# Cross attention with a gate, group by group: a new order of the splits in the first group

## The chip, the cores and the metric

The kernel runs on one core of a Trainium2 chip. The metric is the device time of one execution in microseconds (us), lower is better. The matmul engine is TensorE (PE in the rows; PEld is its loading of weights), VectorE is DVE, ScalarE is ACT, GpSimd is POOL, and SyncE (SP) issues nearly all DMAs.

## What is computed

For each of 32 batches there are 128 rows `x` of 512 numbers and a memory of 128 rows of 256. The reference does, per batch (`d` is 512):

```python
memory_proj = einsum('bme,de->bmd', memory, W_mem)
scores = einsum('bnd,bmd->bnm', hidden_states, memory_proj) / sqrt(D)
attn = softmax(scores, axis=-1)
memory_context = einsum('bnm,bmd->bnd', attn, memory_proj)
gate = sigmoid(einsum('bnf,df->bnd', concat(hidden_states, memory_context), W_gate) + b_gate)
fused = hidden_states + gate * memory_context
return fused * rsqrt(mean(square(fused), axis=-1) + EPS) * norm_w
```

## The kernel before

The work goes in 8 groups of 4 batches (0 to 3). Each matmul operand is split in two parts: a "hi" part (a rounding cast to fp32r, nearly always on ScalarE) and a "lo" part (operand minus hi, a subtraction on VectorE). A product is then three matmuls: hi by hi, hi by lo, lo by hi (`product`, L750). `W_mem` is folded: q = x W_mem gives the scores against the raw memory, and the context is a = attention times raw memory, multiplied by `wt` (W_mem) or by `wa` (W_mem folded with the gate's weights).

For a group g the steps and their names are: x transposed is loaded as one piece (`xt_raw`) and split in four quarters, one for each batch (`split_xt`: `xt_hi`, `xt_lo`); PE makes q (`stage_q`, L764), which is split (`split_q`); PE makes scores (`stage_scores`, L808); softmax follows on VectorE (`softmax_bias`, `normalise`) and ScalarE (`softmax`); the attention is transposed, in 32 by 32 blocks on VectorE (`transpose_blocks`, L537) and then by a DMA out to DRAM and four back (`swap_blocks`, L186), and these exchanged weights are split (`split_at`: `at`); the memory is split (`split_m`: `m_hi`, `m_lo`); PE makes a (`stage_a`, L831), whose halves are added on VectorE (`sum_a`, L550) and split (`split_a`).

Then, for each batch b, PE makes the gate's input (`gate_x` from x, `gate_a` from a) and the context. VectorE adds the bias (`add_bias`, L563), ScalarE takes the tanh in place (`tanh`, L349), VectorE multiplies by the context (`weigh`, L570) and adds x (`fuse`, L577), ScalarE squares and sums (`square`, L343), GpSimd takes the root (`root`), and VectorE scales (`finish`, L585), after which SP stores. The two `row` buffers alternate between batches, so `add_bias` of batch 2 waits until `finish` of batch 0 is done, and batch 3 until that of batch 1.

Everything is ordered by hand: each engine runs one list in program order and waits on semaphores. The lists are software pipelined. While PE does the gates of group g, the other engines prepare group g+1, and the x of group g+2 is split. On PE the order within a group is (`slots`, L885): gate_x of batch 0, `stage_q` of group g+1, gate_a and context of batch 0, `stage_scores` of g+1, then batches 1, 2, 3, then `stage_a` of g+1. The list of the first group (group 0) is written out by itself: `first_slots` on VectorE (L621) and L442 to L455 on ScalarE. From group 1 on both engines use `slots`.

In these lists stand four quarters of the x of group 2, `split_xt(2, 0, b)`. Before the change quarters 0 to 2 are split in the first group and quarter 3 in `slots(1, ...)`. Each cast of a quarter waits for the load and for the gate of the same batch, since the buffer is that of group 0. PE waits for all this at two places around the change. Here is what `stage_a` and `stage_q` wait for (L833, L903, L769 and L770):

```python
pe.wait_ge(m_lo_done, g + 1)        # L903, ahead of stage_a(g + 1)
pe.wait_ge(at_lo_done, g + 1)       # L833, stage_a
pe.wait_ge(xt_lo_done, GB * g)      # L769, stage_q
pe.wait_ge(a_sum_done, GB * g - 2)  # L770, stage_q
```

So `stage_q(2)`, which follows gate_x of batch 0 of group 1, waits for all four lo quarters of group 2 and for the second `sum_a` of group 1 (its q takes the PSUM banks 0 and 1 that hold a). On VectorE `sum_a(1, 0)`, quarter 3 and `sum_a(1, 1)` come right after `weigh(0, 3)`, the end of `first_slots`.

Of the kernel before, what the change touches and what calls it, by code (L numbers as in the profile page):

```python
# [26 lines left out]
def gated_cross_attention(nc, x, x_t, head, mem, mem_t, w_mem_t, w_gate_t, b_gate, norm_w, out):  # L27
# [19 lines left out]
    with ctx:  # L47
# [242 lines left out]
        def _(act):  # L290
            def hi(dst, src):
                return act.copy(dst, src)  # L292

            def split_xt(g, p, b, loads, reuse=True):
                act.wait_ge(ld_xt[p], 16 * loads)
                if reuse:
                    act.wait_ge(gate_made, GB * (g - 2) + b + 1)
                hi(xt_hi[:, p, :, b], xt_raw[:, p, :, b]).then_inc(xt_hi_done, 1)
# [7 lines left out]
            def split_m(g, reuse=True):  # L306
                act.wait_ge(ld_m, 16 * (g + 1))
                if reuse:
                    act.wait_ge(a_made, GB * g)
                hi(m_hi[:, :, :], m_raw[:, :, :]).then_inc(m_hi_done, 1)  # L310

            def split_q(g):
                for k in range(EC):
                    act.wait_ge(q_made, EC * g + k + 1)
                    hi(q_hi[:, k], ps_q[k][:, :]).then_inc(q_hi_done, 1)

            def softmax(g):
                for b in range(GB):
                    if b % 2 == 0:
                        act.wait_ge(bias_done, 2 * g + b // 2 + 1)  # L320
                    last = act.activation(exps[:, b, :], scores[:, b, :], ACT.Exp,
                                          bias=neg_bias[:, b:b + 1], scale=SCALE,
                                          accum_out=exp_sum[:, b:b + 1])
                last.then_inc(exp_done, 1)
# [15 lines left out]
            def square(g, b):  # L340
                n = GB * g + b
                act.wait_ge(fused_done, n + 1)
                act.activation(squares[:, b % 2], row[:, b % 2], ACT.Square, scale=SCALE,  # L343
                               accum_out=mean_sq[:, b:b + 1]).then_inc(sq_done, 1)

            def tanh(g, b):
                n = GB * g + b
                act.wait_ge(z_done, n + 1)
                act.activation(row[:, b % 2], row[:, b % 2], ACT.Tanh, scale=0.5).then_inc(tanh_done, 1)  # L349

            def slots(g, p, loads=None, last=False, split=True):


                if not last:
                    split_xt(g + 1, 1 - p, GB - 1, loads[0])
                split_a(g)
                square(g - 1, GB - 1)
                if not last:
                    split_mt(g + 1)

                if not last:
                    split_q(g + 1)
                tanh(g, 0)
                square(g, 0)
                if split:
                    split_xt(g + 2, p, 0, loads[1])

                if not last:
                    softmax(g + 1)
                tanh(g, 1)  # L370
                if split:
                    split_xt(g + 2, p, 1, loads[1])
                square(g, 1)
                if not last:
                    split_m(g + 1)
                tanh(g, 2)

                if split:
                    split_xt(g + 2, p, 2, loads[1])
                square(g, 2)  # L380
                if not last:
                    split_at(g + 1)
                    tanh(g, 3)
# [56 lines left out]
            split_one_a(2)  # L440
            split_one_a(3)
            split_q(1)  # L442
            softmax(1)
            tanh(0, 0)
            square(0, 0)
            split_xt(2, 0, 0, 1)
            tanh(0, 1)
            square(0, 1)
            split_xt(2, 0, 1, 1)
            split_m(1)  # L450
            split_at(1)
            tanh(0, 2)
            split_xt(2, 0, 2, 1)
            square(0, 2)
            tanh(0, 3)  # L455
            slots(1, 1, loads=(1, 2))
            with act.Fori(1, NG // 2 - 1, 1) as h:
                slots(2 * h, 0, loads=(h + 1, h + 1))
                slots(2 * h + 1, 1, loads=(h + 1, h + 2))
# [11 lines left out]
        def _(dve):  # L471
            def lo(dst, src, high):
                return dve.tensor_tensor(dst, src, high.bitcast(F32), ALU.subtract)

            def split_xt(g, p, b):
                dve.wait_ge(xt_hi_done, GB * (g - 1) + b + 1)
                lo(xt_lo[:, p, :, b], xt_raw[:, p, :, b], xt_hi[:, p, :, b]).then_inc(xt_lo_done, 1)
# [5 lines left out]
            def split_m(g):  # L483
                dve.wait_ge(m_hi_done, g + 1)
                lo(m_lo[:, :, :], m_raw[:, :, :], m_hi[:, :, :]).then_inc(m_lo_done, 1)
# [32 lines left out]
            def softmax_bias(g):  # L518

                for j in range(2):  # L520
                    pair = slice(2 * j, 2 * j + 2)
                    n = 2 * g + j + 1
                    dve.wait_ge(s_made, n)
                    add_halves(scores[:, pair, :], ps_s[j]).then_inc(s_sum_done, 1)
                    dve.wait_ge(s_sum_done, n)
                    dve.reduce_max(row_max[:, pair], scores[:, pair, :], AX.X).then_inc(max_done, 1)
                    dve.wait_ge(max_done, n)
                    dve.tensor_scalar(neg_bias[:, pair], row_max[:, pair], -SCALE, None, ALU.mult).then_inc(bias_done, 1)
# [16 lines left out]
            def split_at(g):  # L545
                dve.wait_ge(at_hi_done, g + 1)
                lo(at[:, :, 1, :].rearrange("p b (i n) -> p i b n", i=QB), swapped[:, :, :, :],
                   at[:, :, 0, :].rearrange("p b (i n) -> p i b n", i=QB)).then_inc(at_lo_done, 1)
# [5 lines left out]
            def split_a(g, b):  # L554
                dve.wait_ge(a_hi_done, GB * g + b + 1)
                lo(a_lo[:, b], a_sum[:, b], a_hi[:, b]).then_inc(a_lo_done, 1)
# [16 lines left out]
            def fuse(g, b, p, loads):  # L573

                dve.wait_ge(u_done, GB * g + b + 1)
                dve.wait_ge(ld_rows[p], 16 * loads)
                dve.scalar_tensor_tensor(out=row[:, b % 2], in0=row[:, b % 2], scalar=0.5, in1=x_rows[:, p, b, :],  # L577
                                         op0=ALU.mult, op1=ALU.add).then_inc(fused_done, 1)

            def finish(g, b, stores=True):  # L580

                dve.wait_ge(rms_done, GB * g + b + 1)
                if stores:
                    dve.wait_ge(stored[b], 16 * g)
                dve.scalar_tensor_tensor(out=result[:, b, :], in0=row[:, b % 2, :], scalar=inv_rms[:, b:b + 1],  # L585
                                         in1=gain[:, :], op0=ALU.mult, op1=ALU.mult).then_inc(out_done, 1)
# [34 lines left out]
            def first_slots():  # L621

                sum_a(0, 0)
                split_xt1(1)
                sum_a(0, 1)
                split_xt1(2)
                split_xt1(3)
                for k in range(EC):
                    dve.wait_ge(wa_hi_done, k + 1)
                    lo(wa_lo[:, k, :], ps_ctx[k][:, :], wa_hi[:, k, :]).then_inc(wa_lo_done, 1)  # L630
                sum_a(0, 2)
                split_a(0, 0)
                sum_a(0, 3)
                dve.wait_ge(wt_hi_done, 1)
                lo(wt_lo[:, :, :], wt_raw[:, :, :], wt_hi[:, :, :]).then_inc(wt_lo_done, 1)
                split_mt(1)
                split_q(1)
                split_a(0, 1)
                split_a(0, 2)
                softmax_bias(1)  # L640
                dve.wait_ge(ld_bias, 16)
                dve.wait_ge(ld_gain, 16)
                add_bias(0, 0, reuse=False)
                split_a(0, 3)
                normalise(1)
                dve.wait_ge(wt_lo_done, 1)
                transpose_blocks(1)
                weigh(0, 0)
                fuse(0, 0, 0, 1)
                add_bias(0, 1, reuse=False)  # L650
                split_xt(2, 0, 0)
                weigh(0, 1)
                fuse(0, 1, 0, 1)
                finish(0, 0, stores=False)
                add_bias(0, 2)
                split_m(1)
                split_at(1)
                split_xt(2, 0, 1)
                weigh(0, 2)
                fuse(0, 2, 0, 1)  # L660
                finish(0, 1, stores=False)
                split_xt(2, 0, 2)
                add_bias(0, 3)
                weigh(0, 3)

# [302 lines left out]
```

## Time and profile before

| | us |
|---|---|
| median of 3 timed runs | 271.5 |
| lowest and highest of them | 270.42 and 272.16 |
| the profiled execution | 272.23 |
| its span, first to last instruction | 270.3 |
| PE busy in it | 261.5 (97%) |
| DVE busy | 211.3 (78%) |
| ACT busy | 124.0 (46%) |
| mean granted clock of PE | 0.991 |

The span is what the rows of the trace count from 0. The profiled execution's own time is 1.93 us longer than its span. All rows are of this one execution. A row of the timeline gives the start, the duration, the engine, the line, the tiles written and read, and in brackets how long the engine stood idle before it and on whom it waited.

### The profile page before, as it was taken

How to read it: one execution, taken by the hardware profiler on the slowest of the kernel's cores; microseconds unless marked ns; L12 is line 12 of the kernel's file. 1: busy time of each engine (PE TensorE's matmuls, PEld its weight loads, DVE VectorE, ACT ScalarE, POOL GpSimd, SP SyncE). 2: the span in 40 equal slices, each digit the busy share in tenths (PEclk: the TensorE clock that was granted, in tenths of full speed). 3: DMA queues.
4: the chain of work that ended last, by engine and by line, in shares of the span. 5: the costliest groups of instructions: out<-in, count | busy, mean ns of one | idle time of the engine just before them, and what ended most of it. 6: DMA issues, size and time to landing. Idle time of an engine off the chain costs nothing.

```text
span 270.3 us, 3832 instructions
## 1 busy us (share of the span) xinstructions
PE 261.5 (97%) x1276; PEld 219.6 (81%) x1276; DVE 211.3 (78%) x360; ACT 124.0 (46%) x282; POOL 30.3 (11%) x71
## 2 busy tenths in 40 slices
PE   8999999979999999999999999999999999999991
PEld 4888888858888888888888888888888888888891
DVE  3888988896968968887868968887878969577564
ACT  4785634553454434534544525535444533433222
POOL 1000001101112100201112101121112011111120
PEclk9999999979999999999999999999999999999999
DMA  6998942405723084403833076221633051211002
GB/s 217 410 417 292 367 161 74 159 5 209 297 79 116 39 322 185 131 26 120 349 116 116 20 273 249 76 79 77 233 106 126 2 205 68 78 41 78 39 39 78
DMA packets 15997, 41.07 MB, mean 152 GB/s; under 512 B 1776, under 2 KB 5616, under 8 KB 14064
## 3 DMA queue, kind: packets, MB, share of 16 engines
q1 hardware_dynamic: 15840, 40.77, 40.7%
q8 instruction: 7, 0.11, 0.2%
q10 hardware_dynamic: 144, 0.13, 0.1%
q14 instruction: 6, 0.05, 0.1%
HBM read 30.67 MB, written 10.22 MB: 151 GB/s over the span
## 4 chain that ended last, share of the span: by engine, by line
PE 85%; DVE 6%; issue 3%; DMA 2%; ACT 2%; SPq 1%; POOL 0%; POOLq 0%; DVEq 0%
PE ps_gate L753 14%; PE ps_gate L752 14%; PE ps_gate L754 14%; PE ps_ctx L752 5%; PE ps_ctx L753 5%; PE ps_ctx L754 5%; PE ps L759 5%; PE ps L752 5%; PE ps L758 5%; PE ps L753 5%; PE ps L754 5%; PE ps_gate L910 1%; DVE scores L516 1%; PE ps L789 1%; SPq L191 1%
## 5 line engine op out<-in xcount | busy, mean ns | idle before, releaser
L752 PE MATMUL ps_gate<-wx_hi,xt_hi 128*128 128x512 f32 (+1 forms) x128 | 49.6, 388 | 0.0
L753 PE MATMUL ps_gate<-wx_lo,xt_hi 128*128 128x512 f32 (+1 forms) x128 | 49.6, 387 | 0.0
L754 PE MATMUL ps_gate<-wx_hi,xt_lo 128*128 128x512 f32 (+1 forms) x128 | 49.4, 386 | 0.0
L349 ACT ACTIVATE row<-row 128x512 f32<-128x512 f32 x31 | 19.6, 631 | 48.5 <-DVE row L563 48.5
L343 ACT ACTIVATE squares<-row 128x512 bf16<-128x512 f32 x31 | 19.5, 630 | 34.5 <-DVE row L577 34.5
L274 POOL TENSOR_TENSOR safe_sq<-mean_sq,eps 128x1 f32<-128x1 f32 x31 | 9.5, 308 | 229.3 <-ACT squares L343 229.3
L570 DVE SCALAR_TENSOR_TENSOR row<-row,ps_ctx 128x512 f32<-128x512 f32 x31 | 21.2, 685 | 15.4 <-ACT row L349 15.4
L563 DVE TENSOR_TENSOR row<-ps_gate,bias 128x512 f32<-128x512 f32 x31 | 21.2, 683 | 13.0 <-PE ps_gate L754 12.2
L754 PEld LDWEIGHTS ps_gate<-wx_hi,xt_lo 128*128 128x128 f32 x128 | 24.0, 188 | 5.0
L752 PEld LDWEIGHTS ps_gate<-wx_hi,xt_hi 128*128 128x128 f32 x128 | 24.1, 188 | 4.5
L753 PEld LDWEIGHTS ps_gate<-wx_lo,xt_hi 128*128 128x128 f32 x128 | 24.1, 188 | 4.3
L585 DVE SCALAR_TENSOR_TENSOR result<-row,inv_rms,gain 128x512 f32<-128x512 f32 x31 | 23.2, 747 | 2.9 <-POOL inv_rms L277 2.9
L292 ACT CAST a_hi<-a_sum 128x256 fp32r<-128x256 f32 x32 | 13.0, 407 | 26.6 <-DVE a_sum L516 26.6
L752 PE MATMUL ps_gate<-wa_hi,a_hi 128*128 128x512 f32 (+1 forms) x64 | 24.7, 386 | 0.0
L753 PE MATMUL ps_gate<-wa_lo,a_hi 128*128 128x512 f32 (+1 forms) x64 | 24.7, 386 | 0.0
L754 PE MATMUL ps_ctx<-wt_hi,a_lo 128*128 128x512 f32 (+1 forms) x64 | 24.7, 386 | 0.0
L754 PE MATMUL ps_gate<-wa_hi,a_lo 128*128 128x512 f32 (+1 forms) x64 | 24.7, 386 | 0.0
L752 PE MATMUL ps_ctx<-wt_hi,a_hi 128*128 128x512 f32 (+1 forms) x64 | 24.7, 386 | 0.0
L753 PE MATMUL ps_ctx<-wt_lo,a_hi 128*128 128x512 f32 (+1 forms) x64 | 24.7, 386 | 0.0
L752 PE MATMUL ps<-xt_hi,w_hi 128*128 128x512 f32 x56 | 22.5, 401 | 1.9 <-DVE a_sum L516 1.9
L754 PE MATMUL ps<-xt_hi,w_lo 128*128 128x512 f32 x56 | 22.5, 402 | 0.0
L753 PE MATMUL ps<-xt_lo,w_hi 128*128 128x512 f32 x56 | 22.5, 401 | 0.0
(112 smaller groups left out, 528.3 us busy)
## 6 DMA issues: line engine op xcount, KB each, us to landing
x_rows<-x_dram SPq DMA_DIRECT2D x8, 1024.0 KB, 5.1
out_dram<-result SPq DMA_DIRECT2D x31, 256.0 KB, 2.1
xt_raw<-x_t_dram SPq DMA_DIRECT2D x7, 1024.0 KB, 8.4
mt_raw<-mem_t_dram SPq DMA_DIRECT2D x8, 512.0 KB, 7.7
m_raw<-mem_dram SPq DMA_DIRECT2D x8, 512.0 KB, 3.4
blocks_dram<-spare SPq DMA_DIRECT2D x7, 256.0 KB, 2.0
spare<-blocks_dram SPq DMA_DIRECT2D x28, 64.0 KB, 2.0
x_rows<-head_dram SPq DMA_DIRECT2D x4, 384.0 KB, 5.1
```

Of the source, the lines that this page charges most:

```text
L274: pool.tensor_tensor(safe_sq[:, b:b + 1], mean_sq[:, b:b + 1], eps[:, :], ALU.add).then_inc(safe_done, 1)
L292: return act.copy(dst, src)
L343: act.activation(squares[:, b % 2], row[:, b % 2], ACT.Square, scale=SCALE, accum_out=mean_sq[:, b:b + 1]).then_inc(sq_done, 1)
L349: act.activation(row[:, b % 2], row[:, b % 2], ACT.Tanh, scale=0.5).then_inc(tanh_done, 1)
L563: dve.tensor_tensor(row[:, b % 2], ps_gate[b % 2][:, :], bias[:, :], ALU.add).then_inc(z_done, 1)
L570: dve.scalar_tensor_tensor(out=row[:, b % 2], in0=row[:, b % 2], scalar=1.0, in1=ps_ctx[b % 2][:, :], op0=ALU.add, op1=ALU.mult).then_inc( ...
L585: dve.scalar_tensor_tensor(out=result[:, b, :], in0=row[:, b % 2, :], scalar=inv_rms[:, b:b + 1], in1=gain[:, :], op0=ALU.mult, op1=ALU.mu ...
L752: pe.matmul(dst, left[0], right[0], start=first, stop=False)
L753: pe.matmul(dst, left[0], right[1], start=False, stop=False)
L754: return pe.matmul(dst, left[1], right[0], start=False, stop=end)
L758: pe.matmul(dst, left[0], right, start=first, stop=False)
L759: return pe.matmul(dst, left[1], right, start=False, stop=end)
```

## The change

Only the order of instructions on ScalarE and VectorE in the first group is changed, and `slots(1, ...)` on ScalarE no longer casts quarter 3 of group 2, since the first group has done it. No instruction is added or taken away; the kernel has one argument more (`second` of ScalarE's `slots`), which shifts later line numbers by 1 or 2.

```diff
@@ ScalarE @@
-            def slots(g, p, loads=None, last=False, split=True):
+            def slots(g, p, loads=None, second=False, last=False, split=True):
-                if not last:
+                if not (second or last):
                     split_xt(g + 1, 1 - p, GB - 1, loads[0])
                 split_a(g)
                 square(g - 1, GB - 1)
...
             split_q(1)
+            split_xt(2, 0, 0, 1)
+            split_m(1)
             softmax(1)
             tanh(0, 0)
+            split_xt(2, 0, 1, 1)
             square(0, 0)
-            split_xt(2, 0, 0, 1)
             tanh(0, 1)
             square(0, 1)
-            split_xt(2, 0, 1, 1)
-            split_m(1)
+            split_xt(2, 0, 2, 1)
+            tanh(0, 2)
             split_at(1)
-            tanh(0, 2)
-            split_xt(2, 0, 2, 1)
             square(0, 2)
+            split_xt(2, 0, 3, 1)
             tanh(0, 3)
-            slots(1, 1, loads=(1, 2))
+            slots(1, 1, loads=(1, 2), second=True)
@@ VectorE, first_slots @@
                 split_a(0, 2)
+                split_xt(2, 0, 0)
                 softmax_bias(1)
...
                 add_bias(0, 1, reuse=False)
-                split_xt(2, 0, 0)
+                split_xt(2, 0, 1)
                 weigh(0, 1)
                 fuse(0, 1, 0, 1)
+                split_m(1)
                 finish(0, 0, stores=False)
                 add_bias(0, 2)
-                split_m(1)
-                split_at(1)
-                split_xt(2, 0, 1)
+                split_xt(2, 0, 2)
                 weigh(0, 2)
                 fuse(0, 2, 0, 1)
+                split_at(1)
                 finish(0, 1, stores=False)
-                split_xt(2, 0, 2)
                 add_bias(0, 3)
                 weigh(0, 3)
```

The order of the instructions themselves, first on ScalarE in the first group, from the softmax (`exps`) to `square` of batch 2. `row<-row` is a tanh, `squares` a square, `xt_hi` a quarter of the x of group 2, `m_hi` the memory and `at` the exchanged weights of group 1. Before:

```order
L321 ACTIVATE exps,exp_sum<-scores,neg_bias 128x128 x4
L349 ACTIVATE row<-row 128x512
L343 ACTIVATE squares,mean_sq<-row 128x512
L292 CAST xt_hi<-xt_raw 128x4x128
L349 ACTIVATE row<-row 128x512
L343 ACTIVATE squares,mean_sq<-row 128x512
L292 CAST xt_hi<-xt_raw 128x4x128
L292 CAST m_hi<-m_raw 128x1024
L292 CAST at<-spare 128x4x4x32
L349 ACTIVATE row<-row 128x512
L292 CAST xt_hi<-xt_raw 128x4x128
L343 ACTIVATE squares,mean_sq<-row 128x512
```

After, at the same place of ScalarE's list, from the row behind the cast of q:

```order
L292 CAST xt_hi<-xt_raw 128x4x128
L292 CAST m_hi<-m_raw 128x1024
L321 ACTIVATE exps,exp_sum<-scores,neg_bias 128x128 x4
L349 ACTIVATE row<-row 128x512
L292 CAST xt_hi<-xt_raw 128x4x128
L343 ACTIVATE squares,mean_sq<-row 128x512
L349 ACTIVATE row<-row 128x512
L343 ACTIVATE squares,mean_sq<-row 128x512
L292 CAST xt_hi<-xt_raw 128x4x128
L349 ACTIVATE row<-row 128x512
L292 CAST at<-spare 128x4x4x32
L343 ACTIVATE squares,mean_sq<-row 128x512
```

Quarter 0 and the memory stand ahead of the softmax, quarter 1 between tanh and square of batch 0, quarter 2 ahead of the tanh of batch 2 and the exchanged weights behind it; behind the last row of each list come the tanh of batch 3 and, now ahead of it, quarter 3.

On VectorE, at the start of the softmax of group 1 (`scores`, `row_max`, `neg_bias`); `a_lo` is the split of a of batches 1 and 2 of group 0. Before:

```order
L473 TENSOR_TENSOR q_lo<-ps,q_hi 128x512 x2
L473 TENSOR_TENSOR a_lo<-a_sum,a_hi 128x256 x2
L516 TENSOR_REDUCE scores<-ps 128x256
L526 TENSOR_REDUCE row_max<-scores 128x2
L528 TENSOR_SCALAR neg_bias<-row_max 128x2
```

After, at the same place of VectorE's list:

```order
L474 TENSOR_TENSOR q_lo<-ps,q_hi 128x512 x2
L474 TENSOR_TENSOR a_lo<-a_sum,a_hi 128x256 x2
L474 TENSOR_TENSOR xt_lo<-xt_raw,xt_hi 128x4x128
L517 TENSOR_REDUCE scores<-ps 128x256
L527 TENSOR_REDUCE row_max<-scores 128x2
```

Quarter 0 of the x of group 2 has come in ahead of the sum of the scores.

On VectorE again, further on, from `weigh` of batch 1 (`row<-row,ps_ctx`) to `add_bias` of batch 3 (the second `row<-ps_gate,bias`); `row<-row,x_rows` is `fuse`, `result` is `finish`. Before:

```order
L570 SCALAR_TENSOR_TENSOR row<-row,ps_ctx 128x512
L577 SCALAR_TENSOR_TENSOR row<-row,x_rows 128x512
L585 SCALAR_TENSOR_TENSOR result<-row,inv_rms,gain 128x512
L563 TENSOR_TENSOR row<-ps_gate,bias 128x512
L473 TENSOR_TENSOR m_lo<-m_raw,m_hi 128x1024
L473 TENSOR_TENSOR at<-spare,at 128x4x4x32
L473 TENSOR_TENSOR xt_lo<-xt_raw,xt_hi 128x4x128
L570 SCALAR_TENSOR_TENSOR row<-row,ps_ctx 128x512
L577 SCALAR_TENSOR_TENSOR row<-row,x_rows 128x512
L585 SCALAR_TENSOR_TENSOR result<-row,inv_rms,gain 128x512
L473 TENSOR_TENSOR xt_lo<-xt_raw,xt_hi 128x4x128
L563 TENSOR_TENSOR row<-ps_gate,bias 128x512
```

After, from the same `weigh` to the same `add_bias`:

```order
L571 SCALAR_TENSOR_TENSOR row<-row,ps_ctx 128x512
L578 SCALAR_TENSOR_TENSOR row<-row,x_rows 128x512
L474 TENSOR_TENSOR m_lo<-m_raw,m_hi 128x1024
L586 SCALAR_TENSOR_TENSOR result<-row,inv_rms,gain 128x512
L564 TENSOR_TENSOR row<-ps_gate,bias 128x512
L474 TENSOR_TENSOR xt_lo<-xt_raw,xt_hi 128x4x128
L571 SCALAR_TENSOR_TENSOR row<-row,ps_ctx 128x512
L578 SCALAR_TENSOR_TENSOR row<-row,x_rows 128x512
L474 TENSOR_TENSOR at<-spare,at 128x4x4x32
L586 SCALAR_TENSOR_TENSOR result<-row,inv_rms,gain 128x512
L564 TENSOR_TENSOR row<-ps_gate,bias 128x512
```

The memory's lo part stands ahead of `finish` of batch 0 and of `add_bias` of batch 2, the exchanged weights behind `fuse` of batch 2, and a quarter of x less lies in this stretch, since each quarter has moved one place up. Lists of PE, GpSimd and SP are as before.

## Rows read from the trace of the kernel before

**Rows 1.** Waits of PE: engine, line, waited for: us in total, times, longest.
```profile
PE ps L752 <- DVE a_sum L516: 1.9, 1, 1.9
```

**Rows 2.** Stretches: length, busy us (count) of PE, PEld, DVE, ACT, POOL, PEclk, DMA.
```profile
16.00:27.00 11.00, 10.75 (x65) 9.33 (x64) 9.26 (x18) 7.57 (x19) 0.00 (x0) 1.00 0.91 340
...
55.10:57.10 2.00, 0.14 (x1) 0.00 (x0) 2.00 (x5) 0.48 (x2) 0.00 (x0) 1.00 0.00 0
57.10:61.00 3.90, 3.86 (x10) 3.09 (x11) 3.76 (x8) 2.24 (x6) 0.40 (x1) 0.56 0.00 0
```

**Rows 3.** Timeline of PE, 33 to 67 us: start, duration.
```profile
33.29 0.39 PE L754 MATMUL ps_gate<-wa_hi,a_lo 128*128 128x512 f32 x1
...
50.42 0.28 PE L758 MATMUL ps<-at,m_hi 128*128 128x256 f32 x1
...
54.86 0.39 PE L754 MATMUL ps_gate<-wx_hi,xt_lo 128*128 128x512 f32 x1
57.14 0.47 PE L752 MATMUL ps<-xt_hi,w_hi 128*128 128x512 f32 x1 [1.89 <-DVE a_sum L516]
...
61.08 0.39 PE L753 MATMUL ps<-xt_lo,w_hi 128*128 128x512 f32 x1
...
66.98 0.28 PE L758 MATMUL ps<-mt,q_hi 128*128 128x256 f32 x1
```

**Rows 4.** Timeline of DVE, 34 to 66 us.
```profile
34.59 0.75 DVE L473 TENSOR_TENSOR a_lo<-a_sum,a_hi 128x256 fp32r<-128x256 f32 x2
36.04 0.69 DVE L516 TENSOR_REDUCE scores<-ps 128x256 f32<-128x512 f32 x1 [0.69 <-PE ps L759]
...
42.53 0.68 DVE L563 TENSOR_TENSOR row<-ps_gate,bias 128x512 f32<-128x512 f32 x1
43.91 0.69 DVE L473 TENSOR_TENSOR xt_lo<-xt_raw,xt_hi 128x512 fp32r<-128x512 f32 x1 [0.70 <-ACT xt_hi L292]
44.52 0.68 DVE L570 SCALAR_TENSOR_TENSOR row<-row,ps_ctx 128x512 f32<-128x512 f32 x1
45.24 0.69 DVE L577 SCALAR_TENSOR_TENSOR row<-row,x_rows 128x512 f32<-128x512 f32 x1
45.85 0.74 DVE L585 SCALAR_TENSOR_TENSOR result<-row,inv_rms,gain 128x512 f32<-128x512 f32 x1
46.63 0.69 DVE L563 TENSOR_TENSOR row<-ps_gate,bias 128x512 f32<-128x512 f32 x1
48.19 1.22 DVE L473 TENSOR_TENSOR m_lo<-m_raw,m_hi 128x1024 fp32r<-128x1024 f32 x1 [0.87 <-ACT m_hi L292]
49.33 0.68 DVE L473 TENSOR_TENSOR at<-spare,at 128x512 fp32r<-128x512 f32 x1
...
53.12 0.68 DVE L563 TENSOR_TENSOR row<-ps_gate,bias 128x512 f32<-128x512 f32 x1
54.50 0.69 DVE L570 SCALAR_TENSOR_TENSOR row<-row,ps_ctx 128x512 f32<-128x512 f32 x1 [0.70 <-ACT row L349]
...
56.31 0.68 DVE L516 TENSOR_REDUCE a_sum<-ps 128x256 f32<-128x512 f32 x1
...
65.08 0.69 DVE L473 TENSOR_TENSOR q_lo<-ps,q_hi 128x512 fp32r<-128x512 f32 x1 [1.09 <-ACT q_hi L292]
```

**Rows 5.** Timeline of ACT, 37 to 49 us.
```profile
37.42 0.40 ACT L321 ACTIVATE exps<-scores,neg_bias 128x128 f32<-128x128 f32 x1 [4.48 <-DVE neg_bias L528]
...
42.65 0.63 ACT L343 ACTIVATE squares<-row 128x512 bf16<-128x512 f32 x1 [2.57 <-DVE row L577]
...
43.28 0.60 ACT L292 CAST xt_hi<-xt_raw 128x512 fp32r<-128x512 f32 x1
...
48.23 0.62 ACT L292 CAST at<-spare 128x512 fp32r<-128x512 f32 x1
```

**Rows 6.** Issue of the x of group 2 on SP, and its us to landing.
```profile
24.16 0.83 SPq L171 DMA_DIRECT2D xt_raw<-x_t_dram  x1
...
xt_raw<-x_t_dram SPq DMA_DIRECT2D x1, 1024.0 KB, 8.4
```

## The prediction

> **What bounds the kernel now.** I read the page first: PE is busy for 97% of the span, so the kernel is bound by matmuls, and only what lets PE stand still or run slowly can be won. Next I read the waits of PE. Behind the opening there is one that matters: 1.9 us, once, on a `sum_a` of VectorE [rows 1]. The timeline of PE places it: the first matmul of `stage_q(2)` starts at 57.14, though the matmul before it started at 54.86 [rows 3]. Then I cut the span into stretches. In the 3.90 us behind the wait the granted clock is 0.56, mostly the lower of its two levels (1.2 instead of 2.4 GHz); before it, and through a small idle time of 0.25 us between 16 and 27 us, it is 1.00 [rows 2]. So one late hand-over costs twice: PE stands still, then runs slowly.
>
> The size of both. Matmuls of this shape normally follow each other by 0.227 us: from 61.08 to 66.98 there are 26 steps (13 more of q's 24, 6 of the gate, 6 of the context, and the first of the scores) [rows 3]. The pause: PE was due at 54.86 + 0.23 = 55.09 and started at 57.14, **2.05 us**. The clock: the eleventh matmul starts at 61.08, so ten steps took 3.94 us instead of 2.27, **1.67 us**. Together 3.72 us, all of it on PE and so on the path that sets the end.
>
> Why VectorE is late: in the first group it stands idle 0.69 us before `scores`, 0.70 before a quarter of x, 0.87 before the memory's lo part, 0.70 before `weigh` of batch 3 [rows 4]. Three of these are waits in which work for later stood ready, or in which ScalarE had not come to the cast, although ScalarE itself was idle for 4.48 us and for 2.57 us [rows 5].
>
> **The change part by part.** The instructions stay the same, so I replay the first group in its new order with the starts and distances of rows 4.
>
> *Quarter 0 and the memory ahead of the softmax.* ScalarE is idle from 37.42 − 4.48 = 32.94 [rows 5]. The quarter's cast waits for the gate of batch 0, made at 33.29 + 0.39 = 33.68 [rows 3], and for its load, landed at 24.16 + 8.4 = 32.56, or 33.4 if counted from the issue's end [rows 6]. So it runs from about 33.7 to 34.3 (0.60, rows 5), and the memory's cast, twice as wide, fits well before 37.42. On VectorE `a_lo` ends at 35.34; the lo part occupies 0.6 to 0.7 us and fits the 0.69 us of idle before `scores` at 36.04 [rows 4]. I cost it at nothing, between 0 and 0.1. The cover is the wait for PE's scores; with it gone, or with a load landing after 34.8 (36.04 less 0.61 for the lo and 0.60 for the cast), the whole chain below is late by the excess.
>
> *Quarter 1 between tanh and square of batch 0.* ScalarE's cast goes into the 2.57 us before 42.65, so VectorE's wait of 0.70 at 43.91 is gone; the lo part starts right behind `add_bias` of batch 1 (42.53, ends 43.21). What is late next is the tanh of batch 1, which starts when the square ends, at 43.28. A tanh takes 0.70 with both hand-overs (the idle before 54.50), so `weigh(0, 1)` starts at 43.98 instead of 44.52.
>
> *The memory's lo part behind `fuse` of batch 1.* `fuse` 0.72 later, 44.70; `m_lo` 0.61 later, 45.31; it occupies 1.14 (48.19 to 49.33), so `finish(0, 0)` is at 46.45 instead of 45.85, and `add_bias(0, 2)`, which waits for it, 0.78 later, at 47.23 instead of 46.63. Queued behind are the store of batch 0 and the next load of memory on SP; the store moves by 0.6 and the load comes earlier. PE's next need of that bank is at 52 us, so this is free.
>
> *Quarter 2, then the exchanged weights behind `fuse` of batch 2.* From `add_bias` to `weigh` it is 1.38 (53.12 to 54.50) and quarter 2 lies in that wait: `weigh(0, 2)` 48.61, `fuse` 49.33, `at` lo 49.94, ending at 50.62 instead of 50.01. ScalarE's cast of `at` now follows the tanh of batch 2, about 0.3 us later than at 48.23, and is done a microsecond before it is needed. This is the wait that the change adds: PE wants `at` at 50.42 [rows 3]. The hand-over from VectorE to PE took 0.15 (sum ended 56.31 + 0.68 = 56.99, PE 57.14), so `stage_a(1)` starts at 50.77: **0.35 us** lost. Bounds: 0 if VectorE keeps its old pace to here, 1.3 if the chain is one microsecond later than I replay it.
>
> *The end of the first group.* `finish(0, 1)` 0.61 behind, 50.55; `add_bias(0, 3)` 0.78 later, 51.33 instead of 53.12; `weigh` 1.38 later, 52.71; the second `sum_a` 1.81 later as before (54.50 to 56.31), 54.52, ending at 55.20. ScalarE's casts of `at` and quarter 3 lie inside its waits there. PE may start `stage_q(2)` at 55.35. PE itself, 0.35 late, is due at 50.77 + (55.09 − 50.42) = 55.44. So the pause goes, by a margin of 0.09 us only; bounds 0 and 0.5 for what is left of it.
>
> *The clock.* With no pause there I take the loss of 1.67 as gone. The nearest row for a wait of 0.35 is the 0.25 us of idle between 16 and 27 at clock 1.00 [rows 2]; the other end is the pause of 2.05 us that cost 1.67. I take nothing, since 0.35 is near the first.
>
> *What is late next.* PE wants the split q of group 2 at 66.98, now 3.37 earlier, 63.61. VectorE was free for it at 65.08 − 1.09 = 63.99, now 1.79 earlier, 62.20; it ends at 62.89, at PE 63.04: 0.57 us to spare. From there on the engines stand to each other as before, and PE has no further wait in rows 1.
>
> **The sum.** 2.05 + 1.67 − 0.35 = **3.37 us**. Against the profiled execution's own 272.23 that is 268.9; against the median of 271.5 it is 268.1. The profiled execution is 0.73 above the median and 1.8 above the fastest run, and nothing shows why, so I forecast the middle of the two, **268.4 us** (1.1% faster).
>
> **The rivals.**
>
> *Only the pause is won.* The fastest run is 270.42, and 272.16 − 270.42 = 1.74 us is almost the clock term. Perhaps some executions of before make the pause without the slow stretch; then there is only 2.05 − 0.35 = 1.70 to gain, and the result is 269.8. For it: that spread. Against it: the only execution with rows has the slow stretch, and the median lies nearer to its time than to the fastest. The Trainium skill, "TensorE: Matmul & The Clock Gate", section "What's actually happening", says that the measuring behind the clock does not reset when the kernel starts, and that the count of slow matmuls therefore varies from run to run of one kernel; by that rule the term is paid in some executions and not in others, and no row here shows an execution without it.
>
> *The wait moves to the exchanged weights.* If the chain on VectorE is late by one or two microseconds (ten hand-overs each 0.1 longer, or the x of group 2 landing at 36 to 37), PE stands at `stage_a(1)` for 0.35 plus that, while the pause at `stage_q(2)` is gone: gains of 2.4 and 1.4, times of 269.1 and 270.1. For it: PE had only 0.41 us in hand at 50.42 (50.01 to 50.42), and the change spends it. Against it: every hand-over above is one that the rows show.
>
> *Slower: that wait takes the clock down as well.* One mechanism, at `stage_a(1)`: the load of group 2's x now stands ahead of the softmax on both engines, so a late landing holds the softmax, the exchange through DRAM and the split of `at`. With the chain later by 1.6 us the wait is 1.95, and if the clock falls as it did at 57.14 the cost is 1.95 + 1.67 = 3.6, all that was won; from there each further microsecond is a loss. With 3 us it is 5.0 − 3.7 = 1.3 slower, 272.8. It needs a landing 4 us or more behind 32.6; the room is 1.4 to 2.2.
>
> **How the numbers follow.** Chances: forecast 0.64 (its own range 267.4 to 269.2), only the pause 0.19, the wait moves 0.12, slower 0.05. About 1% (2.7 us) is what a measurement of this kernel can tell from no change, so "faster" means below 268.8. That holds for four fifths of the forecast (0.52) and a little of the next two (0.06): 0.58. The fifth case loses over 1% in half of its weight: 0.03. The rest, 0.39, is within 1%. The range, 267.2 to 270.3, takes in the forecast with a new wait of 0 and the second case, and leaves out the late end of the third and the last.
>
> **What would show it.** Right: no wait of PE on `sum_a`, the granted clock at 1.00 from 55 to 61, a wait of about 0.3 at the first `ps<-at` matmul (50.7 to 50.8), `add_bias(0, 3)` near 51.3 on VectorE, quarter 0's lo part directly ahead of `scores` at 36.0 with no idle. Wrong: PE still waiting on `sum_a` by over 0.3; a wait on `at` of over 0.6; a slow stretch anywhere behind 50 us; or the same rows as forecast with a time that does not follow them, which would be the first rival.

## The result and the profile after

| | before | after |
|---|---|---|
| median of 7 timed runs, us | 271.06 | 269.55 |
| lowest and highest | 270.42 and 272.77 | 269.34 and 270.07 |
| the profiled execution | 272.23 | 269.55 |
| its span | 270.3 | 267.8 |

The ratio of after to before (of the means of the seven runs) is 0.9935, 95% interval 0.9908 to 0.9962: a gain of 0.65%, where 1.1% was the likeliest. That is within 1%, the case to which the prediction gave 0.39, and not its "faster" (0.58). 269.55 lies in the range given (267.2 to 270.3) and outside the likeliest case's own range (267.4 to 269.2); it is nearest to the first rival's 269.8. The two profiled executions differ by 2.68 us, the medians only by 1.51. Both numbers need an explanation. The median of before is 271.06 here, and was 271.5 in the three runs from which the forecast was made.

The waits of PE in the changed kernel (engine, line, waited for: total, times, longest). The wait on `a_sum` of [rows 1] is gone, and one on the exchanged weights is there:

```profile
PE ps L759 <- DVE at L474: 0.6, 1, 0.6
```

Its busy time by stretch (length, then busy us and count of PE, PEld, DVE, ACT, POOL, then the granted clock and DMA). The stretch that had the clock 0.56 in [rows 2] has 1.00:

```profile
50.00:52.00 2.00, 1.43 (x9) 0.96 (x8) 1.97 (x4) 1.21 (x3) 0.41 (x1) 1.00 0.51 197
...
55.50:59.00 3.50, 3.50 (x17) 2.87 (x17) 3.36 (x8) 1.38 (x4) 0.00 (x0) 1.00 0.00 0
```

PE's timeline, to be read against [rows 3]. `stage_a(1)` was due at 50.54 + 0.23 = 50.77 and starts at 51.50, 0.73 us late (0.35 was forecast); `stage_q(2)` follows gate_x without a gap, at 56.23:

```profile
50.54 0.39 PE L755 MATMUL ps_ctx<-wt_hi,a_lo 128*128 128x512 f32 x1
51.50 0.36 PE L759 MATMUL ps<-at,m_hi 128*128 128x256 f32 x1 [0.57 <-DVE at L474]
...
56.00 0.39 PE L755 MATMUL ps_gate<-wx_hi,xt_lo 128*128 128x512 f32 x1
56.23 0.39 PE L753 MATMUL ps<-xt_hi,w_hi 128*128 128x512 f32 x1
```

VectorE's list, against [rows 4]. The first fence holds three rows of before that are not shown there, the second the rows of the changed kernel:

```profile
6.83 0.43 DVE L473 TENSOR_TENSOR w_lo<-x_rows,w_hi 128x256 fp32r<-128x256 f32 x1 [0.39 <-ACT w_hi L292]
...
39.80 0.69 DVE L534 TENSOR_TENSOR attn<-exps,inv_sum 128x512 f32<-128x512 f32 x1
40.60 0.71 DVE L539 STREAM_TRANSPOSE spare<-attn 128x512 f32<-128x512 f32 x1
```

```profile
7.87 0.43 DVE L474 TENSOR_TENSOR w_lo<-x_rows,w_hi 128x256 fp32r<-128x256 f32 x1 [1.37 <-ACT w_hi L292]
...
34.96 0.75 DVE L474 TENSOR_TENSOR a_lo<-a_sum,a_hi 128x256 fp32r<-128x256 f32 x2
35.63 0.68 DVE L474 TENSOR_TENSOR xt_lo<-xt_raw,xt_hi 128x512 fp32r<-128x512 f32 x1
36.37 0.69 DVE L517 TENSOR_REDUCE scores<-ps 128x256 f32<-128x512 f32 x1
...
40.13 0.69 DVE L535 TENSOR_TENSOR attn<-exps,inv_sum 128x512 f32<-128x512 f32 x1
41.38 0.71 DVE L540 STREAM_TRANSPOSE spare<-attn 128x512 f32<-128x512 f32 x1 [0.56 <-DVE attn L535]
...
44.70 0.69 DVE L571 SCALAR_TENSOR_TENSOR row<-row,ps_ctx 128x512 f32<-128x512 f32 x1
...
46.03 1.22 DVE L474 TENSOR_TENSOR m_lo<-m_raw,m_hi 128x1024 fp32r<-128x1024 f32 x1
...
50.67 0.68 DVE L474 TENSOR_TENSOR at<-spare,at 128x512 fp32r<-128x512 f32 x1
...
52.05 0.69 DVE L564 TENSOR_TENSOR row<-ps_gate,bias 128x512 f32<-128x512 f32 x1
53.44 0.69 DVE L571 SCALAR_TENSOR_TENSOR row<-row,ps_ctx 128x512 f32<-128x512 f32 x1 [0.70 <-ACT row L349]
...
55.25 0.69 DVE L517 TENSOR_REDUCE a_sum<-ps 128x256 f32<-128x512 f32 x1
```

Three things are to be seen. The whole list is 0.37 us later from the opening on (`a_lo` at 34.96 instead of 34.59): in the opening, where the order is unchanged, VectorE waited 1.37 us for a cast of the first loads, where it had waited 0.39. Quarter 0's lo part fills the idle time ahead of `scores`, and the waits for the quarter of x ahead of `weigh(0, 1)` and for the memory are gone, as the change says. And ahead of the transposition there is an idle time of 0.56 us (41.38 − 40.82) where before had 0.11 (40.60 − 40.49); the trace puts it on VectorE's own previous instruction. From there on the list, less the 0.37, is about 0.4 later than the replay of the prediction; the split of the exchanged weights is 0.36 later (50.67 − 0.37 = 50.30, replayed 49.94).

ScalarE, against [rows 5]: the two casts sit in the idle time ahead of the softmax, of which 2.07 us are left:

```profile
34.11 0.62 ACT L292 CAST xt_hi<-xt_raw 128x512 fp32r<-128x512 f32 x1 [0.82 <-PE ps_gate L755]
34.64 1.05 ACT L292 CAST m_hi<-m_raw 128x1024 fp32r<-128x1024 f32 x1
37.75 0.41 ACT L321 ACTIVATE exps<-scores,neg_bias 128x128 f32<-128x128 f32 x1 [2.07 <-DVE neg_bias L529]
```

### The profile page after: what moved, and what is told of

It is laid out like the page before. It is cut to its first block, busy times and chain, and to the rows that moved or that the text cites. A ratio compares the mean times of both kernels' runs of the same rounds, so it can differ in the third digit from the quotient of the medians.

```text
span 267.8 us, 3832 instructions
## 1 busy us (share of the span) xinstructions
PE 259.9 (97%) x1276; PEld 218.1 (81%) x1276; DVE 210.9 (79%) x360; ACT 124.0 (46%) x282; POOL 31.2 (12%) x71
## 4 chain that ended last, share of the span: by engine, by line
PE 85%; DVE 6%; issue 3%; DMA 2%; ACT 2%; SPq 0%; POOL 0%; POOLq 0%; DVEq 0%
PE ps_gate L753 14%; PE ps_gate L754 14%; PE ps_gate L755 14%; PE ps L759 5%; PE ps L760 5%; PE ps_ctx L755 5%; PE ps_ctx L753 5%; PE ps_ctx L754 5%; PE ps L753 5%; PE ps L755 5%; PE ps L754 5%; DMA x_rows<-head_dram 2%; DVE row L571 1%; DVE scores L517 1%; DVE row L564 1%
## 5 line engine op out<-in xcount | busy, mean ns | idle before, releaser
L578 DVE SCALAR_TENSOR_TENSOR row<-row,x_rows 128x512 f32<-128x512 f32 x31 | 21.4, 691 | 1.0
L517 DVE TENSOR_REDUCE a_sum<-ps 128x256 f32<-128x512 f32 x32 | 21.8, 684 | 0.4 <-PE ps L760 0.4
L753 PE MATMUL ps<-xt_hi,w_hi 128*128 128x512 f32 x56 | 21.8, 390 | 0.0
```

What stands on the lines that cost most here:

```text
L517: return dve.tensor_reduce(dst, bank[:, :].rearrange("p (j h s) -> p j s h", j=2, h=2), AX.X, ALU.add)
L753: pe.matmul(dst, left[0], right[0], start=first, stop=False)
```

## The experiments

Two questions: why do the medians differ by so much less than the profiled executions, and where does the idle time ahead of the transposition come from. Then: is the order on VectorE's list what sets the rest, and is there a better one. Times are medians, each beside runs of the kernel before on the same chip.

The last column is from the profile of each kernel: the distance from the first scores matmul of group 1 to that of group 2 on PE, a stretch that holds both places at which PE waits. It is 66.98 − 34.89 = 32.09 us in before and 64.39 − 35.22 = 29.17 in the changed kernel. What lies behind it is 203.3 to 203.4 us in all 13 profiles. What lies ahead of it, the opening, is 34.6 to 35.5 us, and two profiles of one kernel differ by 0.3 to 0.4 us there. So a difference of a few tenths between two times can be the opening's, and the stretch shows what the edits did. Its first row in before, then its first and last in the changed kernel:

```profile
34.89 0.28 PE L758 MATMUL ps<-mt,q_hi 128*128 128x256 f32 x1
```

```profile
35.22 0.28 PE L759 MATMUL ps<-mt,q_hi 128*128 128x256 f32 x1
...
64.39 0.28 PE L759 MATMUL ps<-mt,q_hi 128*128 128x256 f32 x1
```

| kernel | us (lowest to highest) | ratio to before, 95% | stretch, us |
|---|---|---|---|
| before_again | 271.38 (270.19 to 273.23) | 1.0001 (0.9972 to 1.0030) | 32.12 |
| after_again | 269.77 (269.12 to 270.07) | 0.9934 (0.9910 to 0.9958) | 29.21 |
| at_early | 270.15 (269.47 to 270.44) | 0.9955 (0.9934 to 0.9975) | 29.41 |
| both | 269.25 (268.74 to 270.07) | 0.9918 (0.9887 to 0.9949) | 29.15 |
| fill | 270.75 (270.45 to 271.02) | 0.9972 (0.9950 to 0.9995) | 30.53 |
| after_pad4 | 269.35 (268.63 to 270.02) | 0.9920 (0.9891 to 0.9949) | 28.72 |
| both_pad4 | 269.02 (268.67 to 269.48) | 0.9899 (0.9863 to 0.9935) | 28.41 |
| before_pad1, q0_late, q0_only, m_back | 271.25, 269.42, 270.65, 269.45 | one run each, for its profile | 30.94, 29.36, 30.39, 29.46 |

The ratios hang on how many runs of before had the slow stretch beside that kernel (below), so the kernels are compared by their own times, spans and stretches.

**before_again**: no edit.

> The kernel before, unchanged, for the clock of many executions. Theory 'paid in part': the slow stretch behind the pause at stage_q(2) is there in some executions and not in others, so the clocks of the runs fall in two groups (near 0.991 and near 0.997) and the spans of the second are 1 to 2 us shorter. Theory 'always paid': all runs near 0.991, and their times spread by something else.

"Paid in part" holds. The 12 runs of this kernel and the 59 runs of before that stood beside the experiments fall in two groups of spans with nothing between 269.5 and 270.4:

```text
41 runs: span 268.3 to 269.5, median 269.0; mean clock 0.993 or more, but for one
30 runs: span 270.4 to 271.3, median 270.6; mean clock 0.987 to 0.993
```

The distance of the medians, 1.6 us, is near the clock term of 1.67. Both profiles of the unchanged kernel (spans 270.3 and 270.8) are from the second group or next to it, and both have the pause (2.05 and 2.04 us) and the slow stretch; no execution of the first group was profiled. That the first group lacks the slow stretch is so far read from the distance alone; fill puts it to the test.

**fill**: the kernel before, with PE busy in the pause (`second` is true for group 1 alone).

```diff
+                    if b == 0 and second:
+                        pe.wait_ge(z_done, GB)
+                        for _ in range(9):
+                            pe.matmul(ps_gate[1][:, :], xt_hi[:, 1, 0, 0], wx_hi[:, 0], start=True, stop=True)
                     if b == 0 and not last:
                         stage_q(g + 1, 1 - p, first=first)
```

> The kernel before, with nine matmuls of PE (512 columns, result not used, into the free gate bank) between gate_x of batch 0 of group 1 and stage_q(2), that is in the pause. They add work and leave the wait of VectorE as it is. If the second group of times of before (spans of 270.4 and more, clock near 0.992) is the slow stretch behind that pause, it is gone: all spans between 268.5 and 269.6, clock 0.996 or more, median 0 to 0.5 us below that of before. Rival, the slow group comes from elsewhere: a third of the runs still above 270.3.

All 12 spans are between 268.6 and 269.2, while 9 of the 20 runs of before beside them had 270.4 or more. In the stretches of this kernel PE is busy throughout at the full clock, with the nine matmuls in it; they give no result, and `stage_q(2)` starts as late as before, at 57.50, which is 2.04 after it was due. The time is that of the first group of before (the mean clocks of the runs, 0.994 to 0.999, reach lower than the 0.996 expected):

```profile
53.00:57.00 4.00, 4.00 (x19) 3.32 (x18) 3.30 (x6) 1.58 (x4) 1.03 (x2) 1.00 0.17 66
57.00:61.00 4.00, 4.00 (x19) 3.13 (x19) 3.86 (x9) 1.99 (x6) 0.06 (x1) 1.00 0.00 0
```

So the second group is the slow stretch behind this pause: without the standstill it is absent from all 12 runs.

**after_again**: no edit.

> The changed kernel, unchanged, for its idle time of 0.56 us on VectorE ahead of the transposition of group 1's blocks, where before had 0.11. Theory 'instruction fetch': it recurs at the same instruction, with an instruction packet of the same time in the DMA records, and PE waits on the exchanged weights for 0.7 again. Theory 'chance': the idle is 0.1 and the wait 0.3.

The idle time is 0.56 again, PE's wait 0.6 again. An instruction packet stood beside the idle time here as in the first profile. The next run speaks against it as the cause.

**before_pad1**: the kernel before with one instruction more at the start of VectorE.

```diff
+        pad = sb("pad", [P, 8])
...
             dve.memset(warm[:, :], 0.0).then_inc(warm_ready, 1)
+            for i in range(1):
+                dve.memset(pad[:, i:i + 1], 0.0)
```

> The kernel before, with one memset of one column on VectorE at its start, while it waits for the first load, so that each later instruction of VectorE lies one place further, as the transposition does in the change. Theory 'place in the instruction stream': VectorE idles 0.56 us ahead of the transposition of group 1 as in the changed kernel. Rival 'neighbours' (what ScalarE does at that time): 0.11 as in before.

The old order has the 0.56 us too, once the transposition stands one place further. VectorE and PE in this kernel, and the stretch behind the pause:

```profile
41.23 0.71 DVE L540 STREAM_TRANSPOSE spare<-attn 128x512 f32<-128x512 f32 x1 [0.56 <-DVE attn L535]
```

```profile
55.28 0.39 PE L757 MATMUL ps_gate<-wx_hi,xt_lo 128*128 128x512 f32 x1
57.76 0.47 PE L755 MATMUL ps<-xt_hi,w_hi 128*128 128x512 f32 x1 [2.09 <-DVE a_sum L517]
```

```profile
57.00:61.00 4.00, 3.24 (x14) 2.74 (x15) 3.86 (x10) 1.70 (x5) 0.00 (x0) 1.00 0.00 0
```

"Place in the instruction stream" holds against "neighbours". The DMA records of this run have no instruction packet between 40.3 and 41.4, so the load of code that I had taken for the cause is not shown to be one; after_pad4 below has two packets between 40 and 41 us and no such idle time. And here is a pause, with 57.76 − 55.51 = 2.25 us longer than the one of [rows 3], behind which the clock stays at 1.00: the slow stretch is not tied to the length of the pause alone.

**after_pad4**: the changed kernel, with four such instructions.

> The changed kernel, with four such memsets at the start of VectorE. Theory 'place in the instruction stream': the idle ahead of the transposition is 0.1, PE's wait on the exchanged weights shrinks by 0.45 to about 0.2, and the time falls by 0.3 to 0.45 us, unless the idle only moves to a place on the same chain. Rival 'neighbours': 0.56, same time.

The idle time is 0.11 (attn at 40.21, 0.69 long, the transposition at 41.01), and PE starts `stage_a(1)` 0.26 late:

```profile
40.21 0.69 DVE L536 TENSOR_TENSOR attn<-exps,inv_sum 128x512 f32<-128x512 f32 x1
41.01 0.71 DVE L541 STREAM_TRANSPOSE spare<-attn 128x512 f32<-128x512 f32 x1
```

```profile
50.64 0.39 PE L758 MATMUL ps_ctx<-wt_hi,a_lo 128*128 128x512 f32 x1
51.13 0.36 PE L762 MATMUL ps<-at,m_hi 128*128 128x256 f32 x1
```

Four instructions that do nothing for the result take away 0.47 us of wait, and the stretch is 0.45 to 0.49 shorter. The time is 0.2 to 0.4 us below the two medians of the changed kernel, with overlapping runs.

**q0_late**: the changed kernel with quarter 0's lo part behind the transposition.

```diff
-                split_xt(2, 0, 0)
                 softmax_bias(1)
...
                 transpose_blocks(1)
+                split_xt(2, 0, 0)
                 weigh(0, 0)
```

> The changed kernel, with quarter 0's lo part on VectorE behind the transposition of group 1's blocks instead of ahead of the scores. VectorE's chain gets 0.6 us longer, and the transposition has its old place in the stream. Theory 'place in the instruction stream': idle ahead of the transposition 0.1, the wait of PE on the exchanged weights about 0.9 (0.73 less 0.45 and plus 0.6). Rival 'neighbours': idle 0.56, wait 1.3.

Idle 0.12, and `stage_a(1)` 0.87 late (due 49.92 + 0.23, started 51.02): both as "place in the instruction stream" has it.

```profile
51.02 0.36 PE L759 MATMUL ps<-at,m_hi 128*128 128x256 f32 x1 [0.71 <-DVE at L474]
```

**q0_only**: quarter 0 alone moved, from the kernel before.

```diff
             split_q(1)
+            split_xt(2, 0, 0, 1)
             softmax(1)
             tanh(0, 0)
             square(0, 0)
-            split_xt(2, 0, 0, 1)
...
+                split_xt(2, 0, 0)
                 softmax_bias(1)
...
                 add_bias(0, 1, reuse=False)
-                split_xt(2, 0, 0)
                 weigh(0, 1)
```

> The kernel before with quarter 0 alone moved ahead of the softmax, on both engines. Theory 'the next wait takes it': weighing of batch 1 is 0.1 earlier only (tanh behind the square), and the split of the memory still waits for ScalarE's cast, so the pause at stage_q(2) is 1.9 instead of 2.05. Rival 'each part pays for itself': 0.7 us of idle goes and the pause is 1.4 or less.

The pause is 57.21 − 55.32 = 1.89 us, and here too the clock stays at 1.00 behind it. VectorE in this kernel waits for the tanh of batch 1 and for the memory's cast, as long as it waited for the quarter of x and the memory in [rows 4]:

```profile
44.59 0.69 DVE L570 SCALAR_TENSOR_TENSOR row<-row,ps_ctx 128x512 f32<-128x512 f32 x1 [0.71 <-ACT row L349]
...
48.26 1.22 DVE L473 TENSOR_TENSOR m_lo<-m_raw,m_hi 128x1024 fp32r<-128x1024 f32 x1 [0.87 <-ACT m_hi L292]
```

A part of the change that fills one idle time gives it to the next wait.

**m_back**: the changed kernel with the memory's split in its old place on both engines.

```diff
-            split_m(1)
             softmax(1)
...
             square(0, 1)
+            split_m(1)
...
-                split_m(1)
                 finish(0, 0, stores=False)
                 add_bias(0, 2)
+                split_m(1)
```

> The changed kernel with the memory's split back in its place of before on both engines (behind the square of batch 1, behind add_bias of batch 2). Theory 'the next wait takes it': VectorE waits 0.3 to 0.4 for the cast there and PE's wait on the exchanged weights is 0.2 to 0.3 longer than the changed kernel's 0.73. Rival 'the memory is the heart of it': 0.9 us or more longer.

VectorE waits 0.35 for the cast, and PE stands idle 0.81 where it stood idle 0.57: 0.24 more, as "the next wait takes it" has it.

```profile
51.38 0.36 PE L759 MATMUL ps<-at,m_hi 128*128 128x256 f32 x1 [0.81 <-DVE at L474]
```

**at_early**: the exchanged weights earlier.

```diff
-            split_xt(2, 0, 2, 1)
-            tanh(0, 2)
             split_at(1)
+            tanh(0, 2)
+            split_xt(2, 0, 2, 1)
...
-                split_xt(2, 0, 2)
+                split_at(1)
                 weigh(0, 2)
                 fuse(0, 2, 0, 1)
-                split_at(1)
+                split_xt(2, 0, 2)
```

> After, with the exchanged weights split before the weighing of batch 2 on VectorE (cast ahead of the tanh of batch 2) and quarter 2 in their old place behind the fusing. Theory 'one chain': both waits of PE hang on VectorE's one list, so the wait on the exchanged weights (0.6) goes and one of 0.6 to 0.9 at stage_q(2) on sum_a takes its place: same time within 0.3 us. Rival 'the wait is the placement': 0.6 to 0.7 us faster, no wait at stage_q(2).

PE now waits at `stage_q(2)`, 0.90 us (due 55.31 + 0.23, started 56.44), and not at the exchanged weights. The stretch is 0.2 longer, as "one chain" gave (within 0.3); the median is 0.4 to 0.6 above the changed kernel's two, and where the rest of that comes from is not shown:

```profile
56.44 0.47 PE L753 MATMUL ps<-xt_hi,w_hi 128*128 128x512 f32 x1 [0.74 <-DVE a_sum L517]
```

So both waits of PE hang on one list, and the place of this split only chooses which of them is paid.

**both**: at_early, and quarter 3's lo part in VectorE's idle time of 0.70 us ahead of `weigh(0, 3)`, out of the way of the two sums.

```diff
                 add_bias(0, 3)
+                split_xt(2, 0, 3)
                 weigh(0, 3)
...
-                    if b == 0 and not last:
+                    if b == 0 and not (second or last):
                         split_xt(g + 1, 1 - p, GB - 1)
```

> at_early and also quarter 3's lo part ahead of the weighing of batch 3, in VectorE's 0.70 us of idle there, instead of between the two sums. Theory 'one chain': the second sum is 0.6 earlier, so the wait at stage_q(2) is 0 to 0.3 and that on the exchanged weights 0: 0.4 to 0.7 us faster than after. Rival: quarter 3's cast comes too late, weighing slips by 0.3 or more and nothing is won.

The wait at `stage_q(2)` is 0.63 (due 55.11 + 0.23), more than expected: here the split of the exchanged weights itself waits 0.71 for ScalarE. The median is 0.3 to 0.5 us below the changed kernel's two, but the stretch is 29.15 against 29.17 and 29.21, so that gain is not shown to come from the edit.

```profile
55.97 0.47 PE L754 MATMUL ps<-xt_hi,w_hi 128*128 128x512 f32 x1 [0.47 <-DVE a_sum L517]
```

**both_pad4**: both, with the four memsets.

> The kernel both, with four memsets of one column at the start of VectorE as in after_pad4. If the two gains add, the idle ahead of the transposition is 0.1 and the wait of PE at stage_q(2) falls from 0.47 to 0.1 or less: 0.3 to 0.45 us below both, with no wait of PE between 27 us and the end. If something else on VectorE's list is then last, the wait stays at 0.3 or more and the time is that of both.

No wait of PE is left at either place; between 27 and 63 us it is busy throughout, and the stretch is 28.41:

```profile
27.00:50.00 23.00, 23.00 (x112) 19.20 (x111) 22.06 (x38) 12.36 (x28) 2.26 (x4) 1.00 0.54 204
50.00:57.00 7.00, 7.00 (x40) 6.10 (x39) 6.83 (x13) 2.68 (x6) 1.03 (x2) 1.00 0.23 90
57.00:63.00 6.00, 6.00 (x28) 4.99 (x27) 5.38 (x10) 3.45 (x7) 1.02 (x2) 1.00 0.16 61
```

The stretch is 0.74 shorter than that of both, the wait and the slower first step behind it; it is 0.76 to 0.80 shorter than that of the changed kernel. The median is only 0.23 below both, a little less than expected and within their spread, with the latest opening of all profiles (35.53). It is 0.5 to 0.75 below the changed kernel, the lowest of all, and the first group has nothing left to give at these two places.

## Why the prediction was right, and where it was wrong

*The pause of 2.05 us goes*: right. PE runs from gate_x into `stage_q(2)` without a gap. The second sum ends at 55.25 + 0.69 = 55.94, with the hand-over of 0.15 at 56.09, 0.14 ahead of PE's 56.23; the margin was put at 0.09.

*The replay of VectorE's list*: it held to 0.1 us once two shifts are taken off that it did not have. Less the 0.37 of the opening and the 0.45 ahead of the transposition, `weigh(0, 1)` is at 43.88 (replayed 43.98), `add_bias(0, 3)` at 51.23 (51.33), the second sum at 54.43 (54.52).

*Quarter 0 costs nothing*: wrong, by a cost of another kind than the bounds held. The lo part fits its idle time, but it puts the instructions behind it, the transposition among them, one place further, and ahead of the transposition VectorE then stands idle 0.45 us longer. That was the missing piece of the term "0.35 lost at the exchanged weights": it measured 0.73 (0.35 + 0.45, less the 0.1 by which the replay was too slow), inside its bounds of 0 to 1.3, and the start at 50.7 to 50.8 that was named as a sign of being right became 51.50. A wait of over 0.6 there, named as a sign of being wrong, came up by this count (the trace's idle time is 0.57).

*The clock: 1.67 us won in each execution*: this is the step that failed, and it made the likeliest case the wrong one. The trace had the slow stretch, so I took it as paid always, and read the median as nearer to that execution than to the fastest. Of the 71 runs 41 do not pay it. A run without it has no clock term to give, and gains 2.05 − 0.73 = 1.32 us: the spans of the changed kernel's 16 runs (267.0 to 268.0, median 267.7) lie 1.3 below the 269.0 of the first group, and the stretch of fill, which has the late sum but not the slow clock, is 1.3 to 1.4 longer than the changed kernel's. The Trainium skill, "TensorE: Matmul & The Clock Gate", section "What's actually happening", says that one kernel has more or fewer slow matmuls at its start from run to run, because the measuring does not reset when the kernel starts. These runs agree that the slow stretch varies from run to run, here in the middle of a kernel: 30 of 71 have it, 41 do not; that the missing reset is the reason no run here shows. The rival that the prediction set beside this page, "only the pause is won", had 0.19; its 269.8 is nearest to the measured 269.55. That the time lies in the range given does not bear out the likeliest case, for which it is luck: the range was drawn so as to take in this rival. Two slips of the prediction do not bear on this: the middle of 268.9 and 268.1 is 268.5 and not 268.4, and its "fifth case" is the fourth, "slower".

*The profiled executions* paid the clock term before and so gained more. Their stretches differ by 32.09 − 29.17 = 2.92: 3.72 from pause and clock, less 0.73 of the new wait, less 0.08 for the first step behind that wait (51.50 to 51.70, where 50.42 to 50.54 was 0.12), which is 2.91. The spans differ by 2.5, since the opening of the changed kernel took 0.33 longer and the rest 0.09.

*The wait moves to the exchanged weights*: happened in small, as the added wait of the sum. at_early, q0_only and m_back show the mechanism; the full-sized case and the slower one did not happen, and the clock stayed at 1.00 behind the wait of 0.73.

What stays open: why some executions have the slow stretch and others not, and why the transposition idles 0.56 us at one place in the instruction stream and 0.11 at others. The runs tie the idle time to the place, not to what ScalarE does and not to the recorded instruction packets.

## What to carry to other kernels

A clock loss in one trace is the loss of one execution: before it is put into a sum, look at the spread of the timed runs for two groups at its distance. In a list that one engine works off in order, filling one idle time gives the gain to the next wait; replay the whole list up to the instruction for which the bound engine waits, and look for all instructions for which it waits, since earlier for one is later for another. Moving an instruction changes the place in the stream of those that it passes, which cost here 0.45 us, two thirds of the 0.69 us of idle time that quarter 0 was moved to fill. And where the opening of a kernel varies by a few tenths from run to run, compare two orders by the stretch in which they differ.

## What the runs showed of the hardware

- Behind a pause of PE of 2.05 us the granted clock fell to its lower level (0.56 in the mean over 3.9 us) and cost 1.67 us; behind pauses of 2.25 and 1.89 us (before_pad1, q0_only) it stayed at 1.00. By their spans, 30 of 71 executions of the kernel before paid.
- Ahead of VectorE's block transposition the idle time is 0.11 or 0.56 us by the number of instructions ahead of it: 0.11 in the old order, 0.56 with one instruction more (in the changed kernel or by a memset alone), 0.11 with five more. Cause open.
